# A four-layer gated transformer block: bias rows and residuals summed by TensorE, norm weights applied at the eviction of the transposes, norms in pairs of lanes, two weights of self-attention folded into one

### What does this kernel compute?

```python
def _L0_xattn_ref(tgt, memory, ...):      # tgt is layernorm(x), memory is ctx_1024
    qkv = tgt @ qkv_w.T + qkv_b
    q, k, v = jnp.split(qkv, 3, axis=-1)
    ...
    scores = jnp.where(diag[None, :, :], scores, -jnp.inf)   # each token sees itself alone: attn @ v is v
    sa = jnp.einsum('bnm,bmc->bnc', attn, v) @ sa_out_w.T + sa_out_b
    x = _ln(tgt + sa, ln1_g, ln1_b)
    ...                                                      # cross-attention on memory gives ca
    ca = ca @ mha_out_w.T + mha_out_b
    x = _ln(x + ca, ln2_g, ln2_b)
    ff = jax.nn.relu(x @ lin1_w.T + lin1_b) @ lin2_w.T + lin2_b
    return _ln(x + ff, ln3_g, ln3_b)

# layer 0, second part: mixes each token with the one before it
xr = mu_r * x + (1.0 - mu_r) * x_prev
xk = mu_k * x + (1.0 - mu_k) * x_prev
out = sigmoid(xr @ W_r.T) * (square(relu(xk @ W_k.T)) @ W_v.T)

# layer 2, second part: two blocks, a token-routed and a sequence-routed mixture of 8 experts
for l in range(2):
    x = x + _attn(_ln(x, ln1_w[l], ln1_b[l]), ...)           # causal, 16 heads, ends in "@ wo + bo"
    h = _ln(x, ln2_w[l], ln2_b[l])
    x = x + moe(h, gate_w[l], gate_b[l], ...)

x = x + jnp.tanh(g_xattn[0]) * _L0_xattn_ref(_layernorm(x), ctx_1024, ...)
x = x + jnp.tanh(g_ffn[0]) * _L0_ffn_ref(_layernorm(x), ...)
...                                                          # the same for layers 1 to 3
```

### Which lines change?

A norm's statistics and its application now read the sum from PSUM, where TensorE has put it: `add_on` opens the bank with the bias row (and the residual) as products with the identity, and the output projection accumulates onto it. The norm is one pass on VectorE, lanes 0 and 1 ahead of lanes 2 and 3, and its weight and bias, turned once into columns, are applied by ScalarE when it copies the transposes. Only layer 0's last norm keeps a sum on VectorE; GpSimd makes its residual and the gated rows. At the start TensorE multiplies self-attention's value weight with its output weight and adds the identity, so that one product gives the projection and the residual. The token mixing of layer 0 is split between ScalarE and VectorE, each working on two lanes at once. Some `keep_busy` counts are lowered, loads at the start are reordered, and layer 1's context is loaded earlier. The diff, cut:

```diff
         def norm_stats(v, p, it, r, src, ready=None):
 
+            for h in range(2):
+                for j in range(2 * h, 2 * h + 2):
+                    if ready is not None:
+                        wait_first(v, *ready(j))
+                    v.bn_stats(stats[:, j, :], src(j)).then_inc(p["stats_done"].sem, 1)
+                for j in range(2 * h, 2 * h + 2):
+                    wait_first(v, *p["stats_done"].at(it, r, j))
+                    v.bn_aggr(mv[:, j, :], stats[:, j, :]).then_inc(p["var_ready"].sem, 1)
+
+        def norm_rstd(g, p, it, r):
+
+            for h in range(2):
+                wait_first(g, *p["var_ready"].at(it, r, 2 * h + 1))
+                of = slice(2 * h, 2 * h + 2)
+                g.tensor_scalar(veps[:, of], mv[:, of, 1], EPS, None, ALU.add).then_inc(p["veps_ready"].sem, 1)
+                g.wait_ge(*p["veps_ready"].at(it, 2 * r + h))
+                g.tensor_tensor(rstd[:, of], veps[:, of], minus_half[0:T, of], ALU.pow).then_inc(p["rstd_ready"].sem, 1)
+
+        def norm_apply(v, p, it, r, src, dst):
+
             for j in range(LANES):
-                if ready is not None:
-                    wait_first(v, *ready(j))
-                v.bn_stats(stats[:, j, :], src(j)).then_inc(p["stats_done"].sem, 1)
-            for j in range(LANES):
-                wait_first(v, *p["stats_done"].at(it, r, j))
-                v.bn_aggr(mv[:, j, :], stats[:, j, :]).then_inc(p["var_ready"].sem, 1)
-
-        def norm_rstd(g, p, it, r):
-
-            wait_first(g, *p["var_ready"].at(it, r, LANES - 1))
-            g.tensor_scalar(veps[:, :], mv[:, :, 1], EPS, None, ALU.add).then_inc(p["veps_ready"].sem, 1)
-            g.wait_ge(*p["veps_ready"].at(it, r))
-            g.tensor_tensor(rstd[:, :], veps[:, :], minus_half[0:T, :], ALU.pow).then_inc(p["rstd_ready"].sem, 1)
-
-        def norm_apply_affine(v, p, it, r, ra, src, dst, g, b):
-            for j in range(LANES):
-                v.wait_ge(*p["var_ready"].at(it, r, j))
-                v.scalar_tensor_tensor(dst(j), src(j), mv[:, j, 0:1], g, ALU.subtract,
-                                       ALU.mult).then_inc(p["scaled"].sem, 1)
-            v.wait_ge(*p["rstd_ready"].at(it, r))
-            for j in range(LANES):
-                v.wait_ge(*p["scaled"].at(it, ra, j))
-                v.scalar_tensor_tensor(dst(j), dst(j), rstd[:, j:j + 1], b, ALU.mult,
-                                       ALU.add).then_inc(p["normed"].sem, 1)
+                if j % 2 == 0:
+                    v.wait_ge(*p["rstd_ready"].at(it, 2 * r + j // 2))
+                v.tensor_scalar(dst(j), src(j), mv[:, j, 0:1], rstd[:, j:j + 1], ALU.subtract,
+                                ALU.mult).then_inc(p["normed"].sem, 1)
...
+        def keep_turned_affine(act, p, it, r, g, b):
+
+            for j in range(LANES):
+                act.wait_ge(*p["turned"].at(it, r, j))
+                for c in range(KC):
+                    last = act.activation(xT[j][:, c, :], bank_t[j][:, c * T:(c + 1) * T], ACT.Identity,
+                                          bias=b[:, c:c + 1], scale=g[:, c:c + 1])
+                last.then_inc(p["xT_ready"].sem, 1)
...
+                    if not more and onto is not None:
+                        for j in range(2):
+                            pe.wait_ge(*p["rowmin_ready"].at(it, r, j))
+                            onto(j)
...
+        def add_on(pe, j, row_of, residual=False, more=None):
+
+            pe.matmul(bank_s[j][0:T, 0:C], ident[0:T, 0:T], row_of, start=True, stop=False)
+            if residual:
+                for c in range(KC):
+                    pe.matmul(bank_s[j][0:T, c * P:(c + 1) * P], xT[j][:, c, :], ident[:, :], start=False, stop=False)
+            if more is not None:
+                pe.matmul(bank_s[j][0:T, 0:C], ident[0:T, 0:T], more, start=False, stop=False)
+
+        def project_out(pe, p, it, r, w, ready, onto=False, stop=True):
 
             for j in range(LANES):
                 pe.wait_ge(*ready(j))
-                matmuls(pe, bank_s[j][0:T, 0:C], [(OT[j][:, c, :], w[:, c, :]) for c in range(w.shape[1])]) \
-                    .then_inc(p["proj_out"].sem, 1)
+                n = w.shape[1]
+                for c in range(n):
+                    last = pe.matmul(bank_s[j][0:T, 0:C], OT[j][:, c, :], w[:, c, :], start=(c == 0 and not onto),
+                                     stop=(stop and c == n - 1))
+                last.then_inc(p["proj_out"].sem, 1)
...
-        def add_row(v, p, it, r, b):
-
-            for j in range(LANES):
-                v.wait_ge(*p["proj_out"].at(it, r, j))
-                v.tensor_tensor(y[j], bank_s[j][0:T, 0:C], b, ALU.add).then_inc(p["part"].sem, 1)
...
+            load(rows[:, 0:7, :], A["rows"][0:7].partition_broadcast(P), s_wl0)
+            load(X[:, LANES:, :], A["x"][LANES:].rearrange("b t c -> t b c"), s_raw3)
             for dst, name in ((w_q0, "l0_wq"), (w_k0, "l0_wk"), (w_v0, "l0_wv")):
-                weight(dst, name, s_wl0)
+                weight(dst, name, s_wl3)
...
-            sp.wait_ge(*end["l0f"])
             for j in range(LANES):
-                context("l1", 0, j)
+                context("l1", 0, j, p_l0x["v_out"].at(1, a0.tiles - 1, j))
...
+                for n, name in enumerate(("ln3_g", "ln3_b")):
+                    g.tensor_scalar(made[:, n, :], row(name), gates[0:T, 0:1], None, ALU.mult)                        .then_inc(p["rows_made"].sem, 1)
+                g.tensor_tensor(made[:, 2, :], row("ln2_b"), row("lin2_b"), ALU.add).then_inc(p["rows_made"].sem, 1)
+                g.wait_ge(*p["rows_made"].at(it, 2))
+                for j in range(LANES):
+                    g.tensor_tensor(x_at(it, j), x_at(it, j), made[:, 1, :], ALU.add).then_inc(p["x_shifted"].sem, 1)
+                attend_gpsimd(g, a0, p, it)
+                norm_rstd(g, p, it, 1)
+                for j in range(LANES):
+                    g.wait_ge(*p["normed"].at(it, 2, j))
+                    g.tensor_tensor(xa[j], xn[j], row("ln2_g"), ALU.mult).then_inc(p["residual"].sem, 1)
+                for j in range(LANES):
+                    g.wait_ge(*p["residual"].at(it, 0, j))
+                    g.tensor_tensor(xa[j], xa[j], made[:, 2, :], ALU.add).then_inc(p["residual"].sem, 1)
+                norm_rstd(g, p, it, 2)
...
+                act.wait_ge(s_folded, 5)
+                keep_turned_affine(act, p, it, 1, norm0[:, 0, :], norm0[:, 1, :])
                 attend_scalar(act, a0, p, it)
-                keep_turned(act, p, it, 2)
+                keep_turned_affine(act, p, it, 2, norm0[:, 2, :], norm0[:, 3, :])
...
-                for j in range(LANES):
-                    act.wait_ge(*p["turned"].at(it, 0, j))
-                    act.copy(cT[j][:, :, 1:T + 1], three(bank_t[j][:, 0:2 * T], 2)).then_inc(p["xT_ready"].sem, 1)
+                for h in range(2):
+                    act.wait_ge(*p["turned"].at(it, 0, 2 * h + 1))
+                    for i in range(4):
+                        last = act.activation(pair_of(h, off["e"] + i * T + 1, T - 1),
+                                              psum[:, 4 + 2 * h:6 + 2 * h, i % 2 * T:i % 2 * T + T - 1], ACT.Identity,
+                                              scale=omu[:, i:i + 1])
+                    last.then_inc(p["mixed_prev"].sem, 1)
+                act.activation(tiny[:, 19, 0:1], one_col[0:T, :], ACT.Sigmoid)
...
+                    for j in range(LANES):
+                        wait_first(act, *p["normed"].at(it, 2 - l, j))
+                        act.copy(accs[j][:, it, :], bank_s[j][0:T, 0:C]).then_inc(p["acc_kept"].sem, 1)
...
+            pe.wait_ge(s_wl0, 16 * 3)
+            for m in range(KC):
+                for c in range(KC):
+                    last = pe.transpose(bank[1][:, (m * KC + c) * P:(m * KC + c + 1) * P], w_sv[:, c, m * P:(m + 1) * P],
+                                        ident[:, :])
+            last.then_inc(s_fold, 1)
+            pe.wait_ge(s_folded, 2)
+            for c in range(KC):
+                for m in range(KC):
+                    pe.matmul(bank[2][:, c * C:(c + 1) * C], sv_T[:, m * KC + c, :], w_so[:, m, :], start=(m == 0),
+                              stop=False)
+                last = pe.matmul(bank[2][:, c * C + c * P:c * C + (c + 1) * P], ident[:, :], ident[:, :], start=False,
+                                 stop=True)
+            last.then_inc(s_fold, 1)
+            pe.matmul(bank[3][0:T, 0:C], ident[0:T, 0:T], row("sa_b"), start=True, stop=False)
+            for m in range(KC):
+                last = pe.matmul(bank[3][0:T, 0:C], col("l0_sv", m).broadcast_to([P, T]), w_so[:, m, :], start=False,
+                                 stop=(m == KC - 1))
+            last.then_inc(s_fold, 1)
+
+            def turn_rows_of(dst, names):
+                for n, i in enumerate(names):
+                    for c in range(KC):
+                        k = n * KC + c
```

(157 more changed lines are left out.)

130 lines of the change are left out of this document (58 added, 72 removed).

### What does the profiler show before the change?

One profiled execution on the slowest core, in us unless ns is written; L12 is line 12 of the kernel. 1 busy time (PEld: TensorE's weight loads), 2 busy tenths in 40 slices (PEclk: granted clock), 3 DMA queues, 4 the chain that ended last, 5 costly groups with the idle time before them and its releaser, 6 DMA issues.

```text
span 1857.7 us, 37293 instructions
## 1 busy us (share of the span) xinstructions
PE 1636.4 (88%) x12807; PEld 1367.8 (74%) x12807; DVE 799.3 (43%) x2884; ACT 669.4 (36%) x2117; POOL 216.1 (12%) x326
## 2 busy tenths in 40 slices
PE   6988978779999999888489977789999999999977
PEld 5777777678877767776378876668887877777766
DVE  3545555431016666756200126563014444344456
ACT  1614413232106666526023325262323444344411
POOL 0000000000001111111411132015300000000000
PEclk9999999979999999989699998799999999999998
DMA  9300001038601100400289930204850001000000
GB/s 343 139 2 2 1 5 42 25 119 301 165 4 49 50 2 2 163 2 0 87 295 310 316 104 16 75 17 161 295 190 23 2 1 35 2 1 1 1 1 20
DMA packets 103110, 156.50 MB, mean 84 GB/s; under 512 B 12199, under 2 KB 80927, under 8 KB 102247
## 3 DMA queue, kind: packets, MB, share of 16 engines
q1 hardware_dynamic: 97355, 143.53, 23.5%
q0 software_dynamic: 3552, 9.18, 1.4%
q10 hardware_dynamic: 2048, 1.84, 0.3%
HBM read 147.31 MB, written 11.67 MB: 86 GB/s over the span
## 4 chain that ended last, share of the span: by engine, by line
PE 73%; DVE 7%; issue 6%; ACT 5%; DMA 4%; POOL 3%; SPq 1%; DVEq 1%; ACTq 0%; POOLq 0%
PE psum L508 51%; PE psum L577 7%; PE psum L561 5%; PE psum L601 5%; ACT arena L768 3%; DMA moe_b<-in_moe_b 2%; PE psum L488 1%; PE psum L496 1%; SPq L908 1%; POOL rstd L472 1%; POOL stream L1130 1%; PE psum L609 1%; POOL token_rows L1102 1%; DVE arena L482 1%; DMA arena<-expert_out 1%
## 5 line engine op out<-in xcount | busy, mean ns | idle before, releaser
L508 PE MATMUL psum<-region,arena 128*125 128x128 f32 (+4 forms) x2160 | 356.5, 319 | 33.3 <-DVE arena L716 15.7
L508 PEld LDWEIGHTS psum<-region,arena 128*125 128x125 f32 (+2 forms) x2160 | 294.4, 185 | 90.7 <-issue 21.5
L768 ACT ACTIVATE arena<-arena,rowmin 112x375 f32<-112x375 f32 (+1 forms) x584 | 292.7, 508 | 187.5 <-DVE rowmin L687 187.5
L508 PE MATMUL psum<-arena,region 128*128 128x112 f32 (+2 forms) x1984 | 333.9, 326 | 4.3 <-DMA arena<-in_ctxT 1.8
L508 PEld LDWEIGHTS psum<-arena,region 128*128 128x128 f32 x1984 | 271.4, 198 | 66.8 <-issue 7.1
L488 PE MATMUL psum<-identity 128*128 128x128 f32 x1296 | 170.2, 293 | 35.0 <-DMA token_rows<-arena,token_slots 24.0
L488 PEld LDWEIGHTS psum<-identity 128*128 128x128 f32 x1296 | 163.9, 207 | 44.5 <-DMA token_rows<-arena,token_slots 24.1
L577 PEld LDWEIGHTS psum<-identity,arena 112*125 112x125 f32 (+1 forms) x1240 | 141.9, 177 | 62.0 <-ACT arena L768 18.8
L577 PE MATMUL psum<-identity,arena 112*125 112x112 f32 (+1 forms) x1240 | 169.0, 279 | 16.9 <-ACT arena L780 5.5
L508 PE MATMUL psum<-arena 128*128 128x128 f32 (+4 forms) x896 | 138.9, 313 | 0.0
L508 PEld LDWEIGHTS psum<-arena 128*128 128x128 f32 (+2 forms) x896 | 124.6, 189 | 11.6 <-issue 0.7
(11 more groups left out here) (228 smaller groups left out, 1699.1 us busy)
## 6 DMA issues: line engine op xcount, KB each, us to landing
stream<-in_moe_w SPq DMA_DIRECT2D x36, 1024.0 KB, 7.4
arena<-in_moe_w SPq DMA_DIRECT2D x36, 1024.0 KB, 7.4
arena<-in_ctxT SPq DMA_DIRECT2D x32, 375.0 KB, 4.0
stream<-in_e_wg SPq DMA_DIRECT2D x8, 512.0 KB, 4.4
stream<-in_e_wu SPq DMA_DIRECT2D x8, 512.0 KB, 5.6
stream<-in_e_wd SPq DMA_DIRECT2D x8, 512.0 KB, 6.4
region<-in_e_wg SPq DMA_DIRECT2D x8, 512.0 KB, 7.6
region<-in_e_wu SPq DMA_DIRECT2D x8, 512.0 KB, 8.2
```

Of the source, the lines that this page charges most:

```text
L508: last = pe.matmul(dst, l, r, start=(i == 0), stop=(i == n - 1))
L768: last = act.activation(e, e, ACT.Exp, bias=rowmin[:, j, n:n + 1], scale=-1.0, accum_out=rowsum[:, j, h:h + 1])
```

### How fast was the old version?

| what | before |
|---|---|
| time of the profiled execution | 1859.32 us |
| its span | 1857.7 us |
| TensorE matmul (PE) busy | 1636.4 us, 88% |
| VectorE (DVE) busy | 799.3 us, 43% |
| ScalarE (ACT) busy | 669.4 us, 36% |
| GpSimd (POOL) busy | 216.1 us, 12% |
| mean granted clock of TensorE | 0.945 |
| PE on the chain that ended last | 73% |
| VectorE on that chain | 7% |
| time on that chain in which nothing shown is waited for ("issue") | 6% |

### What was expected?

TensorE was taken to bound the kernel, with the hand-over chains around the norms of layers 0 and 2 on its path. Gains 20 + 5 + 10 + 8 + 10 less 12 and 4 made 37 us: 1817 us, 1794 to 1838.

### What happened to the run time?

The kernel now needs 2.4% less time.

The kernel after took 1812.21 us, the median of four runs (1805.45 to 1814.54), against 1854.58 us before. The ratio is 0.9761, with a 95% interval of 0.9727 to 0.9794: 42 us faster.

The account below looks back on a forecast made before the run.

Parts of the forecast that it names:

- The hand-overs: Eight norms in layer 0 and layer 2's blocks: 5.80 us falls to 3.3, floored by 14 fillers; 2.5 us each, 20 us.
- The opening norm of the blocks: Norm opening layer 2's blocks keeps 30 fillers, can only win its idle time; 1.2 us, four times: 5 us.
- the bound of 1.88 us: Opening norm of layer 2's blocks: its idle 1.88 us is all it can win, of which 1.2 us was taken.
- Layer 0's last norm: Idle 7.91 us before the next turn; 5 us won, twice: 10 us.
- The folded self-attention: First product dropped, 5.37 us per turn: 10 us, less about 2 us for making the folded weight at the start.
- Token mixing, the early context and the dropped row adds: Token mixing, early context and the row adds dropped in layers 1 and 2: 10 us won, an estimate.
- TensorE's sums: Sums moved to TensorE in layer 0 and the attentions and blocks: some 29 us of work, 12 us counted as loss.
- the share that lands on the path: Of TensorE's some 29 us of sums, 12 us counted, as cross-attention is 84.7 of 90 us busy.
- The affine evictions: Two evictions per lane, applying the norm's affine: cost 4 us.

### Why was the prediction right in its size, and wrong in three of its terms?

The forecast was 1817 us, between 1794 and 1838; the kernel took 1812.2 us. The main cause is the one named: **the hand-overs around the norms got shorter**. A hand-over is the stretch in which TensorE runs fillers, matmuls whose results nobody reads, while the other engines norm its last product. All stretches around norms together give 39.5 of the 53.7 us between the two traces. That the sum came so close is partly luck: it was 37 us against 42.4 between the medians and 53.7 between the traces, and its terms were off both ways, too low by 5.8 us at the opening norms, too high by 4.3 us at self-attention, and too hard on TensorE's sums.

**The hand-overs, 20 us forecast, 20.7 us found.** The forecast said that without two sums and one pass per lane the data would come in time, and that the 14 fillers, 3.25 us, would be the floor: 2.5 us each at eight places. From the first filler to the first product behind the norm the stretch went from 7.23 to 4.43 us at the first norm, and by 2.6 us on average at the eight. That the fillers are the floor was shown by taking them from 14 to 6: the eight stretches lost another 7.9 us and the kernel took 1805.7 us, a ratio to the kernel before of 0.9718 in place of 0.9761. Of the parts, the sums off VectorE carry most: with the two sums of layer 2's blocks back on it, the stretch took 6.51 in place of 4.36 us, where it had been 7.51 us before the change; at the four places that is 7.4 of the 9.3 us won there. It shows in the stretch and not in the kernel's ratio, which was 0.9767. The pairs of lanes carry almost nothing there: with all four lanes taken together, the first block's stretch was 4.53 us. They count where no filler hides them, as said below.

**The opening norm of the blocks, 5 us forecast, 10.8 found.** The step that failed was the bound of 1.88 us, the idle time read at one of the four places; at the others it was 3.02, 11.02 and 6.31 us. The four stretches won 2.7, 0.8, 0.4 and 6.8 us. The last is the one the forecast missed: at the second turn of the second block the stretch fell from 14.88 to 8.05 us. VectorE's last sum of a turn used to keep it from the loop's end until TensorE was through, and the turn of its loop then took 5.65 us with nothing to hide it; the change gave that sum to TensorE and ScalarE. With that one sum given back to VectorE the stretch was 13.78 us, the loop's turn 5.77 us, and the kernel took 1824.9 us, of which that stretch explains 5.7.

**Layer 0's last norm, 10 us forecast, 8.0 found.** The idle before the next turn fell from 7.91 to 5.26 us the first time and from 7.76 to 3.32 us the second. With fewer fillers ahead of the first, the two stretches lost 3.6 and 4.4 us. Of the 8.0, the pairs of lanes give 2.4: with all four lanes normed together the two stretches grew by 1.2 us each. Of the 5.26 us that are left the first time, VectorE stands still for 2.68 at its loop's end.

**The folded self-attention, 8 us net forecast, 3.7 found.** This step failed: the first product did go, 3.83 us in the first turn and 5.37 in the second, but the forecast did not count the bias row's own products, which the change puts between the turn and the projection. They took 1.89 us in the first turn and 3.49 us in the second, right after an idle stretch, at a granted clock of 0.51. Making the folded weight fell into a time in which TensorE used to wait for weights, until 15.79 us: the first turn came at 21.38 us against 21.04. In the traces of the five other kernels with this start it came at 21.9 to 23.6 us, so the cost is 0.3 to 2.6 us, and the 3.7 us found go with the lowest of it.

**Token mixing, the early context and the dropped row adds, 10 us as an estimate, 11.7 found.** No run took these apart. By the trace, 4.7 us lie in token mixing, 6.1 in layer 1's attention and the turns around it, and 0.9 in the turn between layer 2's iterations.

**TensorE's sums, 12 us against, 3.0 found.** Some 29 us of products were added; the attentions of layers 0 and 2 and of the blocks became 3.0 us longer, and the gate of the first block's first turn 1.2 us. Plain fillers at the same places in the kernel before, 27 us of work, made it 8 us longer, so between 3 and 8 us is what is known. The step that failed is the share that lands on the path, read from how busy the cross-attention is on average. The sums stand in the last step of each attention, where TensorE waited for ScalarE and VectorE, and the projection behind them then runs at full clock: in the blocks 3.62 us at a granted clock of 1.00, against 5.1 to 5.8 us before (0.62 and 0.68 in the two that were read). The Trainium skill, "TensorE: Matmul & The Clock Gate", Part 1, says that a monitor gives the array half or full clock by how busy it has been of late; the trace agrees in part: in the 7.5 us ahead of the first of these projections TensorE was busy for 4.56 us before the change, and the clock went from 0.85 to 0.62; after it TensorE was busy for 8.0 of 8.0 us, and the clock went from 0.63 to 1.00. But in the kernel before, the same projection of layer 0 took 3.68 us in the first turn and 5.36 in the second, behind the same 1.37 us of idle time. The kept clock is still not a source of the gain: with plain fillers at those places in the kernel before, the projections took 3.62 us as well, and the kernel took 1867.5 us, 0.4% more than without. In the blocks the move from VectorE to TensorE wins 7.4 us in the hand-overs. Whether it gives part of that back stays open: with the sums on VectorE and nothing in their place the four attentions took 191.6 against 196.8 us, but they took 196.6 us in the kernel before, which has no sums there either. That kernel's ratio, 0.9767, can't be told from 0.9761.

**The affine evictions, 4 us against.** Two activations per lane in place of one copy lie inside the hand-overs above; no run singled them out. What shows is 0.3 to 0.4 us of waiting for ScalarE at the first product, in six of the eight.

### What carries over to other kernels?

Around a short serial step, read when the last engine in the chain really has the data, and compare it with the fillers that were sized for the old chain: here 14 of them held back 7.9 us in eight stretches that the change had already won. Sums that TensorE can open a bank with cost little where it waits anyway; the bias row of self-attention, put ahead of the product right behind the turn, cost most of its length (turn to product 2.50 us in place of 0.98 in the first turn, 4.88 in place of 1.55 in the second). Ask of every engine what its last instruction in a loop waits for: an engine that gets to the loop's end early takes the turn under the others' work.

### What did the runs show of the hardware that was not expected?

VectorE stands still at the turn of a loop with nothing to wait for that the profile shows: 5.65 us in the second block before, 5.77 us with the last sum given back, 3.39 us (from its last small instruction) in the kernel after, and 1.82 and 2.68 us in layer 0 before and after. What it does in that time no run shows.

The granted clock of the same instructions differs from run to run. The first attention of the first block took 49.8 us in the kernel after and 47.1 us in the one that differs from it by fillers at the norms alone, and 45.3 us where TensorE had no sums there. In the kernel after, TensorE fell to half clock in the middle of that last step (0.63 over the stretch from 757 to 765 us), with each of its sums at 1.06 us in place of 0.60:

```profile
759.28 1.06 PE L861 MATMUL psum<-arena,identity 112*112 x2
760.13 1.06 PE L856 MATMUL psum<-rows,identity 112*112 112x256 f32 x2
...
763.77 0.60 PE L861 MATMUL psum<-arena,identity 112*112 x2
764.21 0.59 PE L856 MATMUL psum<-rows,identity 112*112 112x256 f32 x2
```

So a difference of under 3 us in one such stretch of one trace is no evidence by itself, and the 3.0 us found above for TensorE's sums are no larger than this. The Trainium skill, "TensorE: Matmul & The Clock Gate", Part 1, calls the number of slow matmuls at a kernel's start variable from run to run. No run here counts them, and whether the difference above has the same cause is open.

GpSimd's power step takes longer with more columns: 1.12 us for four lanes before, 0.73 us for two after.
